# Attention and experts on one chip: vectors as one row, queries from turned rows, ten weight tiles staged with the experts

## The edit

The bias and key vectors come as one row and are spread by TensorE. The queries are projected from transposed normalised rows with channels on the partitions; the key product is a matmul with `by_key`. VectorE makes the extremes of all tiles, then the first table. The envelope's exponential is computed once for all heads, and one of the two `term` passes goes. Five weights are split ahead of the slots, three within them, ten in the experts' stage, there cast by VectorE and subtracted by GpSimd. The chain of the first half is placed by hand at slots 33 to 69. The core of the diff:

```
-    EARLY, LATE = 9, 5
+    EARLY, LATE = 5, 10
-    LATE_HIGH_AT = [5 + 4 * n for n in range(LATE)]
+    LATE_HIGH_AT = [8, 11, 13, 16, 18, 21, 23, 26, 28, 31]
...
+    CHAIN = (("pe", 0, 33), ("dve", 0, 38), ("pe", 1, 39), ("act", 1, 41), ("dve", 1, 42), ("pe", 2, 43), ("act", 2, 45),
...
-                sp.dma_start(vecs[:, 0:NW + D + NQ], vectors.partition_broadcast(P)).then_inc(s["proj_loaded"], 16)
+                sp.dma_start(proj_w[:], w_proj).then_inc(s["proj_loaded"], 16)
...
-                for n in range(NRAW):
+                for n in range(FIRST_RAWS):
                     load_weights(n)
...
                 def weights_low(n):
 
                     g = USE[n]
-                    pool.wait_ge(s["weights_hi"], n + 1)
+                    pool.wait_ge(s["weights_hi_late"], n + 1 - NSTAGED)
                     G.tensor_tensor(w_lo[:, g, :], raw[n], w_hi[:, g, :].bitcast(F32),
                                     ALU.subtract).then_inc(s["weights_lo"], 1)
...
+                def queries(i):
+
+                    act.wait_ge(s["q_done"], i + 1)
+                    act.wait_ge(s["columns_ready"], 1)
+                    nc.scalar.activation(tanh_q[i], mixed[i][:], ACT.Tanh, scale=0.5, bias=bias_q[:, 1:2])
+                    nc.scalar.activation(query[i], mixed[i][:], ACT.Identity, bias=bias_q[:, 0:1]).then_inc(s["q_read"], 1)
...
                 for n in range(EARLY):
                     weights_low_first(n)
-                pe.wait_ge(s["parts_ready"], 1)
                 warm_up(WARM_AGAIN, turn[2])
...
+                def keyed(i):
+
+                    dve.wait_ge(s["q_read"], i + 1)
+                    V.scalar_tensor_tensor(query[i], tanh_q[i], 1.0, query[i], ALU.add, ALU.mult).then_inc(s["q_keyed"], 1)
...
+                def weights_high(n):
+
+                    raw_arrived(dve, n)
+                    V.tensor_copy(w_hi[:, USE[n], :], raw[n]).then_inc(s["weights_hi_late"], 1)
...
                 geometry()
+                keyed(0)
                 slopes(0)
-                extremes()
-                for i in range(PIECES):
-                    windows(0, i)
+                extremes(slice(0, NT))
                 kept_strides()
                 ends(0)
                 for i in range(PIECES):
-                    windows(1, i)
-                small_weights()
+                    windows(0, i)
+                for j in range(2):
+                    top_features(j)
+                keyed(1)
+                for i in range(PIECES):
+                    stage_of(1, ROUND[i])
+                for j in range(2, 4):
+                    top_features(j)
```

## The computation

```
xn = layernorm(x)                                     # 1024 x 128 on each core
wave = silu(xn @ w_wave + b_wave)                     # 24 columns: freq, phase, decay, each averaged over 8 heads
q    = silu(xn @ w_query + b_query)                   # 128 columns, 8 heads x 16
pos  = l + k * freq + phase, k = -16 ... 16           # 33 sampled rows for each row l; valid where 0 <= pos < 1024
score = (q . key_weight) * |k| * freq / 4 ; env = exp(-|k| * freq / decay)
attn = softmax(score over valid k) * env, divided by its sum
out  = sum over k of attn * xn[int(pos)]
out  = silu((out * sigmoid(silu(out @ w_se1 + b_se1) @ w_se2 + b_se2)) @ w_out)
x1   = x + out ; xn2 = layernorm(x1)
y    = x1 + shared_expert(xn2) + sum of the 2 best of 8 experts(xn2), each silu(xn2 @ w1) @ w2, hidden 512
```

## Where the time went without the edit

| what | value |
|---|---|
| time, median of 3 runs | 232.22 us (231.37 to 233.19) |
| profiled execution | 229.8 us, span of the slowest core 228.3 us |
| TensorE, VectorE, ScalarE, GpSimd busy | 88%, 70%, 70%, 21% |
| TensorE / VectorE busy, 0 to 45 us | 31.73 / 30.51 us, granted clock 0.89 |
| TensorE / VectorE busy, 65 to 75 us | 10.00 / 8.61 us |
| TensorE busy, 75 to 85, 85 to 95, 95 to 105 us | 8.13, 8.26, 7.14 us |
| TensorE busy, 125 to 135, 150 to 228 us | 10.00, 73.96 us |
| first chunk of the experts' stage | at 115.1 us |

### Its profile

How to read it: one execution, slowest core, us unless ns; L and a number is a source line. 1 busy time by engine, 2 the same in 40 slices (tenths; PEclk the granted TensorE clock), 3 DMA queues, 4 the chain that set the end, 5 groups by cost and what they waited for, 6 DMA issues and landing times.

```text
span 228.3 us, 4848 instructions; the slowest of 8 cores (224.3 to 228.3 us)
## 1 busy us (share of the span) xinstructions
PE 200.6 (88%) x1313; PEld 146.5 (64%) x1313; DVE 159.0 (70%) x398; ACT 160.9 (70%) x296; POOL 48.6 (21%) x45
## 2 busy tenths in 40 slices
PE   6593199993999958968999999999999999999992
PEld 2472044672677734746778677888887888888881
DVE  4527788968688884785745756789688666666661
ACT  2115467893899749975869887888688777777750
POOL 4210002420202010020001234473222303333331
PEclk9999559999799999999999999999999999999999
DMA  4898055577155423222006210112110221111201
GB/s 93 197 264 321 4 187 165 144 276 247 37 135 148 111 80 98 92 96 92 4 16 224 88 38 13 45 47 47 46 49 4 92 46 49 46 47 47 92 0 49
DMA packets 15195, 22.11 MB, mean 97 GB/s; under 512 B 6161, under 2 KB 7857, under 8 KB 15169
## 3 DMA queue, kind: packets, MB, share of 16 engines
q1 hardware_dynamic: 13489, 20.14, 30.0%
q10 hardware_dynamic: 1680, 1.66, 2.4%
HBM read 18.09 MB, written 2.79 MB: 91 GB/s over the span
## 4 chain that ended last, share of the span: by engine, by line
PE 65%; DVE 14%; DMA 7%; issue 6%; ACT 3%; SPq 2%; DVEq 1%; ACTq 0%
PE bank L790 8%; PE bank L877 8%; PE bank L893 7%; PE bank L898 7%; PE bank L879 7%; PE bank L899 7%; PE bank L878 7%; PE bank L810 4%; DMA proj_w<-in_w_proj 3%; DMA diagonals<-parts 2%; PE bank L732 2%; DMA stage<-in_w 2%; DVE sums L1188 1%; SPq L375 1%; PE bank L726 1%
## 5 line engine op out<-in xcount | busy, mean ns | idle before, releaser
L1299 DVE TENSOR_TENSOR operands<-weightT,operands 128x512 fp32r<-128x512 f32 x72 | 55.9, 779 | 30.8 <-ACT operands L677 29.6
L673 ACT ACTIVATE weightT<-bank 128x512 f32<-128x512 f32 x72 | 43.1, 598 | 16.4 <-PE bank L879 15.3
L677 ACT ACTIVATE operands<-bank 128x512 fp32r<-128x512 f32 x72 | 42.7, 593 | 0.0
L790 PE MATMUL bank<-operands 128*128 128x512 f32 x144 | 39.7, 418 | 1.1 <-ACT x L604 1.0
L527 POOL TENSOR_TENSOR acc<-acc,work 128x512 f32<-128x512 f32 x15 | 25.5, 1703 | 60.4 <-DVE work L1322 60.4
L790 PEld LDWEIGHTS bank<-operands 128*128 128x128 f32 x144 | 26.2, 193 | 10.2 <-issue 5.5
L877 PE MATMUL bank<-xT_hi,w_hi 128*128 128x512 f32 x72 | 29.3, 407 | 0.1
L898 PE MATMUL bank<-operands,w_hi 128*128 128x512 f32 x72 | 28.6, 397 | 0.0
L893 PE MATMUL bank<-operands,w_hi 128*128 128x512 f32 x72 | 28.4, 395 | 0.0
L879 PE MATMUL bank<-xT_hi,w_lo 128*128 128x512 f32 x72 | 28.4, 395 | 0.0
L899 PE MATMUL bank<-operands,w_lo 128*128 128x512 f32 x72 | 28.4, 394 | 0.0
(11 more groups left out here) (203 smaller groups left out, 293.7 us busy)
## 6 DMA issues: line engine op xcount, KB each, us to landing
operands<-diagonals SPq DMA_DIRECT2D x16, 512.0 KB, 3.6
work<-gates_by_expert SPq DMA_DIRECT2D x16, 256.0 KB, 3.2
stage<-in_w SPq DMA_DIRECT2D x13, 256.0 KB, 8.2
diagonals<-operands SPq DMA_DIRECT2D x4, 512.0 KB, 10.0
moved<-in_w ACTq DMA_DIRECT2D x3, 256.0 KB, 3.0
xn<-in_w ACTq DMA_DIRECT2D x2, 256.0 KB, 5.0
diagonals<-parts SPq DMA_DIRECT2D x30, 4.0 KB, 2.5
moved<-xn SPq DMA_DIRECT2D x1, 420.0 KB
```

The source lines that it names most:

```text
L673: nc.scalar.activation(hid[:, n % NHID], ups[n % len(ups)][:], ACT.Silu)
L677: nc.scalar.activation(hid_hi[:, m % 2, k], ups[n % len(ups)][:], ACT.Silu).then_inc(s["hidden_hi"], 1)
L790: ins = nc.tensor.matmul(turn[n % NX][:], features[:, j % NF, cols], diagonal[:, j % ND, a * NH * HB:(a + 1) * NH * HB], start=a == 0, sto ...
L1299: V.tensor_tensor(hid_lo[:, m % 2, k], hid[:, n % NHID], hid_hi[:, m % 2, k].bitcast(F32), ALU.subtract).then_inc(s["hidden_lo"], 1)
```

## Forecast, written ahead of the run

VectorE's own chain was to bound the start, TensorE and VectorE (both nearly full) the slots, TensorE the experts' stage. 232.2 - 10 - 1 + 7 = 228.2 us; predicted 228.0, range 221.5 to 233.0.

## On the chip

Change in run time: +5.8%.

The change made the kernel slower: 245.67 us median of 4 runs (245.19 to 246.17) against 232.7 us for the kernel before (now the median of 4 runs), a ratio of 1.0578 with a 95% interval of 1.0517 to 1.0638. The profiled core's span is 243.7 us where it was 228.3.

A forecast was written before the change was run, and what follows sets the result against it.

The forecast's parts named there:

- 10 us saved at the start: Before the first slot: five early weights remove the path through the weights, so first exponents come near 32 us, 10 us earlier.
- 1 us in the slots: Slots, TensorE and VectorE both nearly full: VectorE loses some 5 us of passes but enters with less lead; 1 us off.
- 7 us lost to late weights: Experts' stage, TensorE's at 113 us for 72 chunks: stalls for weights 17 and 15 give back 7 us together.
- Weights 17 and 15: Experts' stage: weight 17, cast behind chunk 31 for 32, stalls 5.4 us; weight 15, behind 26 for 28, costs 1.6.
- the chain that was summed: Weight 17, experts' stage: copy, low part, cast, sum ahead, subtraction take 6.2 us against 0.8 of other work.
- VectorE's own chain: Before the first slot: it sets the start, gaining some 4 us ahead of the slopes, with 8.6 us from extremes to table.
- TensorE's warm-up long past: First slots: the warm-up lies far back, so TensorE may meet them at its lower clock; no separate size given.
- VectorE's lead: Slots: VectorE sheds some 5 us of work but enters with less lead than before; no separate size given.
- The rival named in the prediction: Slots lose 6 us, TensorE waits 4 us more for late weights: 238 us; slower by over 1% had chance 0.11.
- a half clock: Slots, in the rival: together with VectorE lacking its lead, it costs the slots 6 us.

## Afterwards

### Why the prediction was wrong, point by point

The prediction was 228.0 us, faster by 2%; the kernel took 245.67. The forecast summed 10 us saved at the start, 1 us in the slots and 7 us lost to late weights. The measured stages gave 8.8 us saved, then 7.7 and 16.5 us lost.

**The main cause of the slowdown is where the ten late weights are cast.** They stand so close to their units that TensorE waits three times for GpSimd's low parts, 10.8 us in all, and runs at a lower clock after each wait. With only those casts moved some chunks forward (the last from chunk 31 to 25, its unit beginning at chunk 32) the kernel took 229.35 us instead of 245.67, and 0.992 of the kernel before instead of 1.058. The experts' stage fell from 129.7 to 114.0 us, against 113.2 before the change, and the waits from 10.8 to 0.9 us.

**The loss by late weights: mechanism right, size wrong, 7 us against 16.5.**
- Weights 17 and 15, cast one and two chunks ahead of the unit that wants them, were given 5.4 and 1.6 us. They cost 5.89 and 2.01, the first by the chain that was summed: the copy, the low part, the cast, the sum ahead of the subtraction, the subtraction.
- The step that failed first is that only weights 15 and 17 were priced. Weight 13, cast behind chunk 21 for chunk 24, cost 2.91 us. VectorE reached its cast only at 151.31 us, when TensorE had stopped at 150.94, with the second half's statistics just ahead of it, from 149.15 us. GpSimd began a reciprocal root of 1.37 us at 150.91, and the subtraction stood behind it.
- The term left out is the clock after the waits. The granted clock is 0.68 and 0.66 in the stretches from 155 to 160 and from 165 to 170 us, which begin 1.2 and 1.3 us behind the ends of the first two waits, and 0.53 in the stretch that holds the third. Matmuls follow each other by about 0.43 us there instead of 0.235, at 1.2 instead of 2.4 GHz. The sooner casts took 15.7 us off this stage. The shorter waits are 9.9 us of it (10.8 less 0.9), and some 26 matmuls at 0.19 us more each are 4.9; under 1 us is left open. The Trainium skill, "TensorE: Matmul & The Clock Gate", Part 1, has the array at 1.2 GHz after idleness and at 2.4 GHz when busy; the trace agrees in these two levels.

**The start: the time nearly right, the path not shown.** The first exponent was expected near 32 us, 10 us earlier, and came at 32.99, 8.8 us earlier; the forecast had read 42.31 us for it in the kernel before, where the timeline has 41.75. The forecast had VectorE's own chain set that moment, and TensorE's warm-up long past. In the trace the features of the first slot were ready at about 32.5 us, and TensorE went from its six warm-up matmuls (from 30.81 us) into the first exponent without idle time. The two chains ended within about half a microsecond of each other, with TensorE's last.

**The slots: wrong, 7.7 us longer where 1 us shorter was forecast.** The prediction weighed only the load of TensorE and VectorE, VectorE's lead and the clock. The step that failed is that the diagonals, which reach TensorE by way of DRAM, were priced at nothing. TensorE ran the exponents of seven slots from 32.99 us and then waited 11.1 us, to 48.77, for the third diagonal. Its chain was the clear of the odd tiles' diagonals in DRAM (issued at 26.5 us, landed at 36.9), the spread of tile 1 (its slopes written into the cleared diagonals), its landing (4.8 us) and the load (3.55 us). The kernel before issues that clear at 10.60 us, where it costs nothing, and spreads tile 1 at 28.50. The change put the clear behind the first two diagonal loads, and the loads of three weights and the moved rows ahead of that spread. With the clear issued early and the spread and the diagonal's load put ahead of weights and rows, the kernel took 240.37 us, 5.3 us less. With that order alone it took 247.24 in its one run, with the early clear alone 242.6. With both of these and the casts sooner, the slots took 76.6 us, 4.3 of them the wait for a diagonal: 72.3 without it, against 73.3 before the change. That is about the 1 us that was forecast, but no run tries VectorE's smaller load alone.

**The rival named in the prediction** had the slots 6 us longer by VectorE's lost lead and a half clock, and 4 us more of waits for weights, for 238 us. It had the right side, and both losses larger than the forecast, though below the measured 7.7 and 16.5 us. In the slots it had VectorE late where a DMA was. The half clock did come, a granted 0.50 from 48.7 to 52 us, behind that wait and not at the first slots, where it was 1.00 (33.0 to 37.6 us).

**Only part of the loss in the slots came back by moving the clear and the queue's order.** With these moved and the late casts sooner the kernel took 225.1 us, a ratio of 0.975 to the kernel before, 3 us below the forecast, with 4.3 us of waiting for a diagonal left. With the fourth diagonal's load moved ahead as well it took 225.5 us. The wait then fell on the fifth diagonal, 3.6 us. What would remove it wasn't found out.

### What to carry to other kernels

When work is deferred beside the stage that consumes it, count the whole chain from its place in the order to its consumer, the other duties of each engine in it too, and check each item, not only the last. Add the matmuls that may run at the lower clock after each wait. A start that is made shorter meets the next input in line: follow every input of the first steps, the DMA ones above all, and keep transfers that need no data where the queue is idle.

### What the runs showed of the hardware that was not expected

**The same pair of clears, 512 KB each from SBUF to DRAM, took 4.3 to 11.9 us from issue to landing (median of the pair).** In the kernel after, the pair issued at 3.42 us took 4.3, and the pair that TensorE came to wait for, issued at 26.5 us behind two diagonal loads, 9.9. Without the weights and rows behind it that pair took 8.9. In the kernel before the pairs took 8.0 and 11.9 us, but there nothing waited for them. Put back to 10.8 us in the kernel after, the pair took 6.9. What else in flight sets the time was not tried apart.

**A wait of 2 us was followed by the lower clock once, and once not.** In the kernel after TensorE stood still for 2.01 us, to 163.66, and from 165.19 us matmuls took 0.63 us instead of 0.40. With the clear and the queue's order moved it waited 2.00 us, to 39.50, and the granted clock from 39.4 to 44.0 us was 1.00.

**Some VectorE operations stretch while GpSimd works.** The timelines of the kernel after have the same cast once with GpSimd idle when it starts and once beside it:

```profile
145.31 0.41 DVE L1348 CAST w_hi<-moved 128x512 fp32r<-128x512 f32 x1
...
136.05 1.49 DVE L1348 CAST w_hi<-sums 128x512 fp32r<-128x512 f32 x1
```
```profile
135.54 1.72 POOL L511 TENSOR_TENSOR w_lo<-sums,w_hi 128x512 fp32r<-128x512 f32 x1
```

The long cast ends at 137.54 us, 0.28 us after the subtraction, and a cast at 141.57 ends at 143.08, again 0.28 us after a GpSimd sum that ends at 142.80. That looks like a hold for the whole instruction, not a sharing. The Trainium skill, "SBUF — State Buffer", "SBUF: two separate sides", describes the shared port pair as an exclusive lock in which the loser blocks; by that rule, the trace agrees. Not every GpSimd instruction does it: the cast at 151.31 us took 0.42 us beside the reciprocal root of 128 by 4 values (150.91 to 152.28 us). What the stretching costs was not tried. It makes VectorE later, and so may have a part in the wait for weight 13; but with the casts sooner a cast at 141.16 us still took 1.50 us, and TensorE's waits for low parts were 0.9 us in all.
